# Sorting the edges of a graph layer: features one round later, four list buffers, and the second word's product on GpSimd

## The chip, the cores and the metric

The kernel runs on one core of a Trainium2 chip. The metric is the device time of one execution in microseconds (us). Five engines work side by side, each through its own queue in order: TensorE (PE), VectorE (DVE), ScalarE (ACT), GpSimd (POOL) and SyncE (SP). They wait for each other by semaphores.

## The reference

A graph layer and a layer of experts over 12500 nodes of 256 features. There are 212500 edges (src, dst, weight).

```python
x = x + A @ (layernorm(x) @ W) + b      # A: sum over the edges, weight * row dst into row src
xn = layernorm(x) * gamma + beta
x = x + sum over the two best of 8 experts of gate * (gelu(xn @ W1[e] + b1[e]) @ W2[e] + b2[e])
```

## The kernel before

**Stages.** First a sort puts each edge into the list of the 128-row tile (98 tiles) that its src belongs to. Beside it the features layernorm(x) @ W are computed. Then GpSimd gathers the features of each tile's edges (line 577), TensorE sums them by tile, and tokens are routed to experts, computed and collected.

**A sort round.** There are 32 rounds (k), of 52 columns of edges each, in 4 subrounds (s) of 13 columns. VectorE's sort_round (line 740) goes through these steps: the product of the ranks in PSUM with the digit mask (L744); the digit masks of round k+1 (L679 ranks_wanted, L685 ranks_weighted) with a reduction (L749) between them; the statistics of 500 rows of x in rounds 0 to 24 (L725, L731); the tile masks oh (L761, L766); at_slot (L774), which marks the slot of each edge in its list; and then M. M holds two words for each edge. The first word of M is at_slot times word 0 (L780), the second at_slot times word 1 (L782), each 128 x 2080 elements. M has a single buffer: the first word waits until the last placing matmul of the round before is done (s_main). After M stands scales0 (L737, L738).

**TensorE.** before(k+1) (L1253, L1255) makes the ranks of the next round. Then place (L1265) multiplies oh with M for each subround, 13 matmuls into one of two PSUM banks. In rounds 0 to 24 the features of the same round stand between: transpose_x (L1240) behind subrounds 0 and 2, feature_product (L1288) behind subrounds 1 and 3.

**ScalarE.** lists_out (line 1099) turns the result of each subround into list_at (L1106), where the list goes, and listed (L1108), the list; it then keeps the room (L1111, L1112). There are two buffers of list_at and listed. Before it writes one, it waits until the transfer of two lists earlier has landed (s_list_st). Behind the lists of subrounds 0 and 2 stands xT0_out (L1133), behind those of 1 and 3 features_out (L1141), which copies the features out of PSUM and stores them. norm0 (L1125) normalizes x at the start of a round, std0 (L1117) stands at its end.

**GpSimd.** append (L531) writes a list to edge_lists in HBM, an indirect DMA for each subround. It waits until the list is written, and until the append of two subrounds earlier has landed.

**SyncE.** Loads x for round k+2 once norm0 of round k is done (line 360), and behind each load writes three blocks of zeros to expert_in (line 363). When all lists have landed it loads them (line 386) and the gathers begin.

Of the kernel before, what the change touches and what calls it, by code (L numbers as in the profile page):

```python
# [6 lines left out]
f32 = mybir.dt.float32  # L7
bf16 = mybir.dt.bfloat16
i32 = mybir.dt.int32
ALU = mybir.AluOpType  # L10
# [66 lines left out]
def gnn_moe(nc, x, src, dst, edge_weight, gnn_W, gnn_b, gamma, beta, Wr, br, W1, b1_cols, W2, b2, out):  # L77
    P = 128
# [17 lines left out]
    RC = BC * SUBS  # L96
# [9 lines left out]
    FQ = SUBS // 4  # L106
# [45 lines left out]
    with ctx:  # L152
        def sb(name, shape, dt=f32):
            return ctx.enter_context(nc.sbuf_tensor(name, shape, dt))

        def sem(name):
            return ctx.enter_context(nc.semaphore(name))

        def sem2(name):
            return [sem(f"{name}{s}") for s in range(2)]  # L160
# [47 lines left out]
        listed = [sb(f"listed{s}", [P, 4 * SL], bf16) for s in range(2)]  # L208
        list_at = [sb(f"list_at{s}", [P, 1], i32) for s in range(2)]
# [47 lines left out]
        s_list_st = sem2("s_list_st")  # L257
# [77 lines left out]
        def _(sp):  # L335
# [43 lines left out]
            for s in range(2):  # L379
                sp.wait_ge(s_list_st[s], 16 * (ROUNDS * SUBS // 2))  # L380
# [123 lines left out]
        def _(pool):  # L504
# [20 lines left out]
            def append(n, h, first):  # L525

                hold(pool, s_lists, n + 1)
                if not first:

                    hold(pool, s_list_st[h], (n - h) * 8)  # L530
                q.indirect_dma_start(out=edge_lists, out_offset=bass.IndirectOffsetOnAxis(ap=list_at[h][0:TILES, 0:1], axis=0),  # L531
                                     in_=listed[h][0:TILES, :].bitcast(f32), in_offset=None,
                                     compute_op=ALU.bypass).then_inc(s_list_st[h], 16)
# [108 lines left out]
        def _(dve):  # L642
# [97 lines left out]
            def sort_round(k, s, first, last, feat):  # L740
# [41 lines left out]
                v.tensor_tensor(M[:, :, SL:2 * SL], at_slot, words_f[1][:, cols, None].broadcast_to([P, RC, SL]),  # L782
                                ALU.mult).then_inc(s_m, 1)
# [3 lines left out]
            assert ROUNDS0 % 2 == 1 and ROUNDS0 < ROUNDS  # L787
# [307 lines left out]
        def _(act):  # L1095
# [3 lines left out]
            def lists_out(n, h, first):  # L1099

                act.wait_ge(s_main, n + 1)
                if not first:

                    act.wait_ge(s_room, n - 1)
                    hold(act, s_list_st[h], (n - h) * 8)
                a.activation(list_at[h][0:TILES, :], room[h][0:TILES, :], ACT.Identity, scale=1.0 if h else -1.0,  # L1106
                             bias=list_base[0:TILES, h:h + 1])
                a.activation(listed[h][0:TILES, :].rearrange("p (s j f) -> p s j f", s=SL, j=2),  # L1108
                             ps[0:TILES, 4 + h, 0:4 * SL].rearrange("p (j s f) -> p s j f", j=2, f=2),
                             ACT.Copy).then_inc(s_lists, 1)  # L1110
# [34 lines left out]
            def sort_round(k, par, first, feat, feat_next):  # L1145
                if feat:
                    norm0(k, par, first)
                for s in range(SUBS):
                    lists_out(k * SUBS + s, s % 2, first and s < 2)
                    if feat and (s + 1) % FQ == 0:  # L1150
                        j = (s + 1) // FQ - 1
                        if j % 2 == 0:
                            xT0_out(k * 2 + j // 2, j // 2, first)
                        else:
                            features_out(k * 2 + j // 2, j // 2, first)
                if feat_next:
                    std0(k + 1)

            act.wait_ge(s_pool_const, 1)
            std0(0)  # L1160
            sort_round(0, 0, True, True, True)
            sort_round(1, 1, False, True, True)
            with act.Fori(1, ROUNDS0 // 2) as i:
                sort_round(i * 2, 0, False, True, True)
                sort_round(i * 2 + 1, 1, False, True, True)
            sort_round(ROUNDS0 - 1, 0, False, True, False)
            if ROUNDS > ROUNDS0 + 1:
                with act.Fori(ROUNDS0, ROUNDS - 1) as i:
                    sort_round(i, 0, False, False, False)
            sort_round(ROUNDS - 1, 1, False, False, False)  # L1170
# [65 lines left out]
        def _(pe):  # L1236
# [55 lines left out]
            def sort_round(k, par, first, last, feat):  # L1292

                if not last:
                    before(k + 1, False)
                pe.wait_ge(s_oh, k + 1)
                pe.wait_ge(s_m, k + 1)
                for s in range(SUBS):
                    place(k * SUBS + s, s, par, first and s < 2)
                    if feat and (s + 1) % FQ == 0:  # L1300
                        j = (s + 1) // FQ - 1
                        if j % 2 == 0:
                            transpose_x(k, j // 2)
                        else:
                            feature_product(k, j // 2)
# [3 lines left out]
            sort_round(0, 0, True, False, True)  # L1309
            sort_round(1, 1, False, False, True)  # L1310
            FP = ROUNDS0 // 2
            with pe.Fori(1, FP) as i:
                sort_round(i * 2, 0, False, False, True)
                sort_round(i * 2 + 1, 1, False, False, True)
            sort_round(ROUNDS0 - 1, 0, False, False, True)
            if ROUNDS > ROUNDS0 + 1:
                sort_round(ROUNDS0, 1, False, False, False)
                with pe.Fori(FP + 1, ROUNDS // 2 - 1) as i:
                    sort_round(i * 2, 0, False, False, False)
                    sort_round(i * 2 + 1, 1, False, False, False)  # L1320
                sort_round(ROUNDS - 2, 0, False, False, False)
# [153 lines left out]
```

## Time and profile before

| | |
|---|---|
| median of 3 runs | 3548.2 us (3543.5 to 3554.3) |
| profiled execution | 3545.84 us, its span 3544.1 us |
| sort, up to the load of the lists | 605.66 us |
| gathers and experts, until 3206 us | 2600 us |
| collecting, until the end | 338 us |

In the timeline a row gives the start in us, the length in us, the engine with line and operation, what is written and read, how many instructions are merged (x13), and in brackets the idle time of the engine just ahead of it with what ended it. In the rows of the windows the number in brackets behind each busy time is the number of instructions.

### The profile page before, as it was taken

To read this page: it belongs to the slowest core of one execution; us is meant where nothing else is said; L and a number is where in the kernel's file an instruction comes from. 1 tells how busy PE (TensorE), PEld (TensorE's weight loads), DVE (VectorE), ACT (ScalarE), POOL (GpSimd) and SP (SyncE) were. 2 spreads that over 40 slices of the span, in tenths; PEclk is the share of its full clock that TensorE was granted. 3 is DMA by queue.
4 is the path that set the end of the run, shared out by engine and by line. 5 is a ranking of instruction groups with operands and counts; after the bars stand their busy time and mean duration, and the time that the engine had idled before them with its cause. 6 is when DMAs were issued, how large, how long until landed. Compare 5 with 4: busy or idle time off the path is not lost.

```text
span 3544.1 us, 43996 instructions
## 1 busy us (share of the span) xinstructions
PE 2626.4 (74%) x13818; PEld 2245.9 (63%) x13818; DVE 1721.3 (49%) x4378; ACT 649.2 (18%) x1608; POOL 2363.8 (67%) x2396
## 2 busy tenths in 40 slices
PE   4888884344528778668886788849987799898886
PEld 3676674333427666557775677738776687787674
DVE  9888887433423443424444244433445344443444
ACT  1444431000001111111121111111211122121211
POOL 1333333777777777777777777777777777776566
PEclk8888887667768888789998899979998899999998
DMA  3444431333345665467664567546764676677998
GB/s 125 152 152 146 145 122 34 110 116 116 111 148 178 193 184 174 126 190 222 192 198 139 178 210 219 181 146 213 222 208 146 201 249 216 209 251 242 309 312 268
DMA packets 447750, 642.75 MB, mean 181 GB/s; under 512 B 71357, under 2 KB 343828, under 8 KB 447556
## 3 DMA queue, kind: packets, MB, share of 16 engines
q0 software_dynamic: 112288, 299.43, 28.0%
q1 hardware_dynamic: 280629, 287.82, 25.5%
q10 hardware_dynamic: 54638, 53.18, 4.4%
q8 instruction: 89, 1.46, 0.2%
q14 instruction: 106, 0.86, 0.1%
HBM read 489.49 MB, written 150.71 MB: 181 GB/s over the span
## 4 chain that ended last, share of the span: by engine, by line
POOL 56%; issue 20%; PE 10%; DMA 6%; DVE 5%; SPq 1%; ACT 1%; ACTq 0%; POOLq 0%; DVEq 0%
POOL U L577 51%; POOL expert_in L589 5%; DMA edge_lists<-listed,list_at 4%; PE ps L1255 3%; PE ps L1288 2%; PE ps L1407 2%; DMA U<-in_b_cols 1%; DVE U L1042 1%; PE ps L1265 1%; PE ps L1394 1%; PE ps L1253 1%; DVE U L782 0%; SPq L403 0%; DMA U<-expert_in 0%; POOL U L617 0%
## 5 line engine op out<-in xcount | busy, mean ns | idle before, releaser
L577 POOL DMA_INDIRECT U<-features,U x1862 | 1798.7, 966 | 573.6 <-issue 567.0
L1352 PE MATMUL ps<-U 128*128 128x256 f32 x3724 | 956.9, 421 | 633.4 <-DMA U<-features,U 633.2
L1352 PEld LDWEIGHTS ps<-U 128*128 128x128 f32 x3724 | 790.8, 214 | 787.5 <-DMA U<-features,U 607.3
L1407 PE MATMUL ps<-U 128*128 128x256 f32 x2464 | 572.3, 385 | 11.3 <-ACT U L1192 11.3
L1394 PE MATMUL ps<-U 128*128 128x256 f32 x2464 | 559.7, 379 | 4.9 <-DVE U L938 4.8
L1394 PEld LDWEIGHTS ps<-U 128*128 128x128 f32 x2464 | 465.5, 189 | 75.9 <-DVE U L938 9.5
L1407 PEld LDWEIGHTS ps<-U 128*128 128x128 f32 x2464 | 462.8, 193 | 78.8 <-ACT U L1192 16.7
L885 DVE TENSOR_SCALAR U<-iota_row,U 128x128 f32<-128x128 f32 x1862 | 487.4, 362 | 14.1 <-PE ps L1352 12.7
L1192 ACT ACTIVATE U<-ps,U 128x256 f32<-128x256 f32 x616 | 258.7, 472 | 1184.6 <-PE ps L1394 1184.6
L531 POOL DMA_INDIRECT edge_lists<-listed,list_at x128 | 182.5, 1425 | 419.3 <-issue 341.3
L938 DVE COPY U<-ps 128x512 f32<-128x512 f32 x154 | 106.3, 690 | 718.4 <-PE ps L1240 718.0
L945 DVE TENSOR_TENSOR U<-ps,U 128x512 f32<-128x512 f32 x154 | 106.4, 691 | 417.7 <-PE ps L1407 417.6
L617 POOL DMA_INDIRECT U<-expert_out,slot x196 | 189.1, 965 | 103.8 <-issue 54.8
L589 POOL DMA_INDIRECT expert_in<-U,slot x196 | 191.8, 979 | 76.0 <-issue 59.4
L1288 PE MATMUL ps<-Wg,U 128*125 128x256 f32 x400 | 134.5, 495 | 76.2 <-ACT U L1133 73.1
L1240 PE MATMUL ps<-ident,U 128*128 128x128 f32 (+1 forms) x1012 | 150.0, 278 | 42.1 <-DMA U<-in_b_cols 30.1
L1265 PE MATMUL ps<-U 128*98 128x162 bf16 x1664 | 149.4, 245 | 33.6 <-DVE U L782 28.6
L1265 PEld LDWEIGHTS ps<-U 128*98 128x98 bf16 x1664 | 139.0, 133 | 37.7 <-issue 34.2
L1240 PEld LDWEIGHTS ps<-ident,U 128*128 128x128 f32 (+1 forms) x1012 | 121.3, 146 | 60.5 <-DMA U<-in_b_cols 35.7
L1288 PEld LDWEIGHTS ps<-Wg,U 128*125 128x125 f32 x400 | 91.7, 240 | 101.2 <-ACT U L1133 84.9
L1255 PE MATMUL ps<-U,ones_bf 128*128 128x312 bf16 (+11 forms) x1536 | 149.7, 250 | 0.0
L1182 ACT ACTIVATE U<-ps 128x512 f32<-128x512 f32 x49 | 29.3, 599 | 655.1 <-PE ps L1240 655.1
(161 smaller groups left out, 1786.3 us busy)
## 6 DMA issues: line engine op xcount, KB each, us to landing
U<-in_W SPq DMA_DIRECT2D x230, 512.0 KB, 4.6
expert_in<-zeros SPq DMA_DIRECT2D x77, 512.0 KB, 6.4
U<-expert_in SPq DMA_DIRECT2D x154, 256.0 KB, 4.8
expert_out<-U ACTq DMA_DIRECT2D x154, 256.0 KB, 5.0
U<-features,U POOLq DMA_INDIRECT x1862
U<-in_b SPq DMA_DIRECT2D x115, 128.0 KB, 5.0
residual<-U SPq DMA_DIRECT2D x49, 256.0 KB, 4.9
U<-residual SPq DMA_DIRECT2D x49, 256.0 KB, 6.1
```

What stands on the lines that cost most here:

```text
L577: q.indirect_dma_start(out=gathered[:, s * CPT + c, :], out_offset=None, in_=features[:, :], in_offset=bass.IndirectOffsetOnAxis(ap=src_ro ...
L589: q.indirect_dma_start(out=expert_in[:, :], out_offset=bass.IndirectOffsetOnAxis(ap=slot[0:n, 2 * j + t, k:k + 1], axis=0), in_=tok_ring[0 ...
L617: q.indirect_dma_start(out=y_ring[0:n, 4 * r + 2 * t + k, :], out_offset=None, in_=expert_out[0:G0[part_of(j) + 1] * GT, :], in_offset=bas ...
L885: last = v.tensor_scalar(onehot_w[:, s * CPT + c, :], iota_row[:, :], row_f[:, u:u + 1], edge_wf[:, u:u + 1], ALU.is_equal, ALU.mult)
L1192: a.activation(hT[:, k, :], ps[:, HB + k // 2, GT * (k % 2):GT * (k % 2) + GT], ACT.Gelu, bias=b1g[:, h, k:k + 1]).then_inc(s_h, 1)
L1240: return nc.tensor.transpose(out_, in_, ident[0:n, 0:n])
L1255: last = mm(ps[:, s // PB, at + (c + 1) * HB_:at + BC * HB_].rearrange("p (c b) -> p c b", b=HB_), ones_bf[:, :], ohp[:, s * BC + c, None, ...
L1265: last = mm(ps[0:TILES, 4 + s % 2, 0:2 * MW], oh[par][:, s * BC + c, :], M_bf[:, s * BC + c, :], start=(c == 0), stop=(c == BC - 1))
L1288: last = mm(ps[0:R0, 7, D * t:D * t + D], xT0[h][:, t * KD + k, :], Wg[:, k, :], start=(k == 0), stop=(k == KD - 1))
L1352: last = mm(ps[:, AGG + s, 0:D], onehot_w[:, s * CPT + c, :], gathered[:, s * CPT + c, :], start=(c == 0), stop=(c == CPT - 1))
L1394: last = mm(ps[:, HB + k // 2, GT * (k % 2):GT * (k % 2) + GT], W1g[:, KD * h + j, k * P:(k + 1) * P], xT[:, j, :], start=(j == 0), stop=( ...
L1407: last = mm(ps[:, YB, j * D:(j + 1) * D], hT[:, k, j * P:(j + 1) * P], W2g[:, KH * h + k, :], start=(k == 0), stop=(k == KH - 1))
```

## The change

The sort of the new kernel runs as follows.

- There are four buffers (LB) of listed and list_at. ScalarE waits for the transfer of four lists earlier. GpSimd's append still waits for the landing of two subrounds earlier.
- The features of round k go through TensorE and ScalarE in round k+1: transposes behind subrounds 0 and 2, the first feature product behind subround 1, the second behind the ranks. norm0 stands behind the lists, std0 behind norm0.
- TensorE makes the ranks of round k+2 (before(k + 2)) behind the placing of round k.
- The second word of M is written by GpSimd (second_words), ahead of the appends of the round. VectorE's at_slot waits for the second word of the round before.

```diff
+        LB = 4
+        listed = [sb(f"listed{s}", [P, 4 * SL], bf16) for s in range(LB)]
+        list_at = [sb(f"list_at{s}", [P, 1], i32) for s in range(LB)]
 # GpSimd
+            def append(k, s):
+                b, same_side = s % LB, (s - 2) % LB
+                hold(pool, s_lists, k * SUBS + (s + 1))
+                if not (isinstance(k, int) and k == 0 and s < 2):
+                    hold(pool, s_list_st[same_side], k * (SUBS // LB * 16) + (s + 2) // LB * 16)
+            def second_words(k):
+                hold(pool, s_at, k + 1)
+                if not (isinstance(k, int) and k == 0):
+                    hold(pool, s_main, k * SUBS)
+                q.tensor_tensor(M[:, :, SL:2 * SL], at_slot, words_f[1][:, bass.ds(k * RC, RC), None].broadcast_to([P, RC, SL]),
+                                ALU.mult).then_inc(s_m, 1)
+            second_words(0)
             for s in range(SUBS):
-                append(s, s % 2, s < 2)
+                append(0, s)
             with pool.Fori(1, ROUNDS) as i:
+                second_words(i)
                 for s in range(SUBS):
-                    append(i * SUBS + s, s % 2, False)
+                    append(i, s)
 # VectorE, sort_round
+                if not first:
+                    dve.wait_ge(s_m, k)
                 v.tensor_tensor(in_pairs(at_slot), ...
-                v.tensor_tensor(M[:, :, SL:2 * SL], at_slot, words_f[1][:, cols, None].broadcast_to([P, RC, SL]),
-                                ALU.mult).then_inc(s_m, 1)
 # ScalarE
+                if not (isinstance(k, int) and n < LB):
+                    hold(act, s_list_st[b], k * (SUBS // LB * 16) + s // LB * 16)
             def std0(i):
                 act.wait_ge(s_var0, i + 1)
+                if not (isinstance(i, int) and i == 0):
+                    act.wait_ge(s_xn0, i)
+            def sort_round(k, par, features, normed, deviation):
                 for s in range(SUBS):
-                    lists_out(k * SUBS + s, s % 2, first and s < 2)
+                    lists_out(k, s)
+                    if features:
+                        m = (k - 1) * 2 + s // 2
+                        if s % 2 == 0:
+                            xT0_out(m, s // 2, isinstance(k, int) and k == 1)
+                        elif s == 1:
+                            features_out(m, 0, isinstance(k, int) and k == 1)
+                if normed:
+                    norm0(k, par, isinstance(k, int) and k == 0)
+                if deviation:
                     std0(k + 1)
+                if features:
+                    features_out((k - 1) * 2 + 1, 1, isinstance(k, int) and k == 1)
 # TensorE, sort_round
-                if not last:
-                    before(k + 1, False)
                 pe.wait_ge(s_oh, k + 1)
+                pe.wait_ge(s_m1, k + 1)
                 pe.wait_ge(s_m, k + 1)
                 for s in range(SUBS):
                     place(k * SUBS + s, s, par, first and s < 2)
+                    if features:
+                        if s % 2 == 0:
+                            transpose_x(k - 1, s // 2)
+                        elif s == 1:
+                            feature_product(k - 1, 0)
+                if not last:
+                    before(k + 2, False)
+                if features:
+                    feature_product(k - 1, 1)
```

## Rows read from the trace of the kernel before

**Rows 1.** Page, chain that ended last: shares of the span by line.
```profile
POOL U L577 51%; POOL expert_in L589 5%; DMA edge_lists<-listed,list_at 4%; PE ps L1255 3%; PE ps L1288 2%; PE ps L1407 2%; DMA U<-in_b_cols 1%; DVE U L1042 1%; PE ps L1265 1%; PE ps L1394 1%; PE ps L1253 1%; DVE U L782 0%; SPq L403 0%; DMA U<-expert_in 0%; POOL U L617 0%
```

**Rows 2.** Windows: stretch, length, busy by engine, granted clock, DMA share, GB/s.
```profile
314.50:332.40 17.90, 14.53 (x131) 12.29 (x130) 15.37 (x24) 7.32 (x25) 5.70 (x4) 0.90 0.42 140
...
511.55:526.67 15.12, 9.46 (x99) 8.66 (x97) 14.73 (x15) 2.10 (x12) 5.16 (x4) 0.84 0.03 9
```

**Rows 3.** Chain in order of time, a feature round: start, length, what.
```profile
316.05 5.89 DMA edge_lists<-listed,list_at
...
323.28 3.23 PE ps L1288 x8
```

**Rows 4.** Timeline of GpSimd: first appends of rounds 0, 24, 26, 31.
```profile
63.64 1.14 POOL L531 DMA_INDIRECT edge_lists<-listed,list_at  x1 [61.13 <-ACT listed L1108]
...
497.33 0.96 POOL L531 DMA_INDIRECT edge_lists<-listed,list_at  x1 [6.42 <-issue]
...
526.67 1.30 POOL L531 DMA_INDIRECT edge_lists<-listed,list_at  x1 [7.89 <-issue]
...
594.82 0.96 POOL L531 DMA_INDIRECT edge_lists<-listed,list_at  x1 [5.12 <-issue]
```

**Rows 5.** Timeline of VectorE in a round with features.
```profile
314.82 0.85 DVE L679 TENSOR_TENSOR U<-U 128x1352 bf16<-128x1352 bf16 x1
...
322.66 1.21 DVE L774 TENSOR_TENSOR U<-U 128x2080 bf16<-128x2080 bf16 x1
...
324.01 2.33 DVE L780 TENSOR_TENSOR U<-U 128x2080 f32<-128x2080 bf16 x1
...
326.25 2.32 DVE L782 TENSOR_TENSOR U<-U 128x2080 f32<-128x2080 bf16 x1
```

**Rows 6.** Timeline of VectorE in a round without features.
```profile
509.96 0.85 DVE L679 TENSOR_TENSOR U<-U 128x1352 bf16<-128x1352 bf16 x1
...
516.71 1.24 DVE L774 TENSOR_TENSOR U<-U 128x2080 bf16<-128x2080 bf16 x1
...
518.11 2.33 DVE L780 TENSOR_TENSOR U<-U 128x2080 f32<-128x2080 bf16 x1
```

**Rows 7.** Timeline of all engines: placing and lists of a round with features.
```profile
331.02 1.11 PE L1265 MATMUL ps<-U 128*98 128x162 bf16 x13
...
332.61 0.28 ACT L1108 ACTIVATE listed<-ps 98x160 bf16<-98x160 f32 x1
...
333.63 1.99 PE L1288 MATMUL ps<-Wg,U 128*125 128x256 f32 x8
...
333.91 0.96 POOL L531 DMA_INDIRECT edge_lists<-listed,list_at  x1 [6.75 <-issue]
...
335.17 1.44 POOL L531 DMA_INDIRECT edge_lists<-listed,list_at  x1 [0.30 <-issue]
...
336.52 0.27 ACTq L1143 DMA_DIRECT2D features<-U  x1
```

**Rows 8.** Timeline: an append beside the words of VectorE.
```profile
325.00 2.17 POOL L531 DMA_INDIRECT edge_lists<-listed,list_at  x1 [0.30 <-issue]
```

**Rows 9.** Timeline of TensorE: the placing of three rounds without features.
```profile
508.67 4.19 PE L1265 MATMUL ps<-U 128*98 128x162 bf16 x52 [1.03 <-issue]
...
522.91 6.62 PE L1265 MATMUL ps<-U 128*98 128x162 bf16 x52 [5.33 <-DVE U L782]
...
578.77 5.50 PE L1265 MATMUL ps<-U 128*98 128x162 bf16 x52 [3.83 <-issue]
```

**Rows 10.** Timeline of GpSimd at the start: two selects.
```profile
2.09 0.18 POOL L518 TENSOR_SCALAR_AFFINE_SELECT real_row<-ones 128x1 f32<-128x1 f32 x1
2.22 0.28 POOL L520 TENSOR_SCALAR_AFFINE_SELECT lower<-ones 128x128 f32<-128x128 f32 x1
```

**Rows 11.** DMA issues, 100 to 480 us, then 505 to 600 us.
```profile
edge_lists<-listed,list_at POOLq DMA_INDIRECT x84, 5.8
...
edge_lists<-listed,list_at POOLq DMA_INDIRECT x28, 2.5
```

More of the change, by code:

```diff
@@ L207, in gnn_moe @@
         words_f = [w.bitcast(f32) for w in (word0, word1)]
-        listed = [sb(f"listed{s}", [P, 4 * SL], bf16) for s in range(2)]
-        list_at = [sb(f"list_at{s}", [P, 1], i32) for s in range(2)]
+        LB = 4
+        listed = [sb(f"listed{s}", [P, 4 * SL], bf16) for s in range(LB)]
+        list_at = [sb(f"list_at{s}", [P, 1], i32) for s in range(LB)]
+        assert SUBS % LB == 0
         list_base = sb("list_base", [P, 2])
@@ L256, in gnn_moe @@
              "s_room").split())
-        s_list_st = sem2("s_list_st")
+        s_list_st = [sem(f"s_list_st{s}") for s in range(LB)]
         s_over, s_over_ps, s_flag = map(sem, "s_over s_over_ps s_flag".split())
@@ L377, in _ @@
                 zero_slots(n)
-            for s in range(2):
-                sp.wait_ge(s_list_st[s], 16 * (ROUNDS * SUBS // 2))
+            for s in range(LB):
+                sp.wait_ge(s_list_st[s], 16 * (ROUNDS * SUBS // LB))
             for s in range(2):
@@ L522, in _ @@
             pool.sem_inc(s_pool_const, 1)
[L525 to L533, printed above, removed]
-            pool.wait_ge(s_cleared, 16 * 3)
+            def append(k, s):
[3 more added lines that the diff above has]
+                    hold(pool, s_list_st[same_side], k * (SUBS // LB * 16) + (s + 2) // LB * 16)
+                q.indirect_dma_start(out=edge_lists, out_offset=bass.IndirectOffsetOnAxis(ap=list_at[b][0:TILES, 0:1], axis=0),
+                                     in_=listed[b][0:TILES, :].bitcast(f32), in_offset=None,
+                                     compute_op=ALU.bypass).then_inc(s_list_st[b], 16)
+            pool.wait_ge(s_cleared, 16 * 3)
+            def second_words(k):
[5 more added lines that the diff above has]
+            second_words(0)
             for s in range(SUBS):
-                append(s, s % 2, s < 2)
+                append(0, s)
             with pool.Fori(1, ROUNDS) as i:
+                second_words(i)
                 for s in range(SUBS):
-                    append(i * SUBS + s, s % 2, False)
+                    append(i, s)
             for s in range(2):
@@ L1097, in _, with lists_out @@
             act.wait_ge(s_zero, 1)
-            def lists_out(n, h, first):
+            def lists_out(k, s):
+                n, h, b = k * SUBS + s, s % 2, s % LB
                 act.wait_ge(s_main, n + 1)
-                if not first:
+                if not (isinstance(k, int) and n < 2):
                     act.wait_ge(s_room, n - 1)
-                    hold(act, s_list_st[h], (n - h) * 8)
-                a.activation(list_at[h][0:TILES, :], room[h][0:TILES, :], ACT.Identity, scale=1.0 if h else -1.0,
+                if not (isinstance(k, int) and n < LB):
+                    hold(act, s_list_st[b], k * (SUBS // LB * 16) + s // LB * 16)
+                a.activation(list_at[b][0:TILES, :], room[h][0:TILES, :], ACT.Identity, scale=1.0 if h else -1.0,
                              bias=list_base[0:TILES, h:h + 1])
-                a.activation(listed[h][0:TILES, :].rearrange("p (s j f) -> p s j f", s=SL, j=2),
+                a.activation(listed[b][0:TILES, :].rearrange("p (s j f) -> p s j f", s=SL, j=2),
                              ps[0:TILES, 4 + h, 0:4 * SL].rearrange("p (j s f) -> p s j f", j=2, f=2),
@@ L1167, in _ @@
[L1167 to L1170, printed above, removed]
+            sort_round(0, 0, False, True, True)
+            sort_round(1, 1, True, True, True)
+            FP = ROUNDS0 // 2
+            with act.Fori(1, FP) as i:
+                sort_round(i * 2, 0, True, True, True)
+                sort_round(i * 2 + 1, 1, True, True, True)
+            sort_round(ROUNDS0 - 1, 0, True, True, False)
@@ L1172, in stds @@
+            sort_round(ROUNDS0, 1, True, False, False)
+            with act.Fori(FP + 1, ROUNDS // 2) as i:
+                sort_round(i * 2, 0, False, False, False)
+                sort_round(i * 2 + 1, 1, False, False, False)
             def stds(p):
@@ L1290, in feature_product, with sort_round @@
                 last.then_inc(s_hw_ps, 1)
-            def sort_round(k, par, first, last, feat):
-                if not last:
-                    before(k + 1, False)
+            def sort_round(k, par, first, last, features):
                 pe.wait_ge(s_oh, k + 1)
+                pe.wait_ge(s_m1, k + 1)
                 pe.wait_ge(s_m, k + 1)
```

41 lines of the change are left out of this document (8 added, 33 removed).

## The prediction

> **What bounds the kernel now.** I read the chain of waits first [rows 1]: half of the span is GpSimd issuing the gathers of line 577, which start when the sort is over. The change touches only the sort, which lasts until about 605 us, so what is won or lost there moves everything behind it one for one; the gathers and the experts are as before. The sort's pace shows best in the start of the first append of each round on GpSimd [rows 4]: 63.64 us in round 0, 497.33 in round 24, 594.82 in round 31. That is 433.69 / 24 = 18.07 us for a round with features and 97.49 / 7 = 13.93 for one without. From round 0's append to round 31's it is 531.18 us.
>
> Two stages, two limits. In a round without features VectorE works 14.73 of 15.12 us [rows 2]: it is the bound. In a round with features it works 15.37 of 17.90, so something else ends last, and the chain in order of time names it [rows 3]: an append's transfer lands 5.89 us after its start, and only then the chain goes on to the second feature product. Between them stands ScalarE, which waits for the landing before it writes the third list and, behind that, the copy which the product reads; behind the product stand TensorE's rank matmuls of the next round. The landing takes 5.8 us over the feature rounds and 2.5 in the rounds after them [rows 11], where no zeros are written to expert_in.
>
> **Four buffers and features one round later.** ScalarE no longer waits for a landing (the buffer is free four lists later), the second feature product comes behind the rank matmuls, and the rank matmuls run a round ahead. This takes the stall of rows 3 off the path: by itself it would leave VectorE, at 15.4 us, as the bound, which would be worth 24 x (18.07 - 15.4) = 64 us. What is late next is decided by the other edit.
>
> **The second word on GpSimd.** VectorE loses 2.32 us a round [rows 5], GpSimd gains one product of 128 x 2080 f32. No row shows GpSimd doing arithmetic on two tensors. The nearest row is the moved instruction itself: 2.32 us on VectorE, which reads both inputs at once. If GpSimd reads them one after the other it takes twice that, 4.65 us, which I take. Below: an affine select of 128 columns takes 0.28 us and of one column 0.18 [rows 10], 0.8 ns a column, so 2080 columns are 1.8 us, two inputs 3.6 and with the start 3.8. Above: two reads and a write one after the other, 3 x 1.8 + 0.18 = 5.6. Each end is worth 31 x 0.9 = 28 us. The Trainium skill (GPSIMD Engine Reference, section Performance versus the Vector engine) speaks against the move, elementwise work of two inputs being about half as fast there, with 4.5 us for 2048 f32. No run here shows it yet; an estimate by that page is 4.6 us, and the sum would end 2 us earlier.
>
> What stands in GpSimd's queue matters more than its price. second_words(k+1) comes behind all four appends of round k, and place(k+1) needs its result, as M is a single buffer. So product, placing, list, appends and the next product form one ring. From the end E of one product, in a feature round:
> - 0.24 us to the first placing matmul (as long as the matmul at 522.91 [rows 9] came after VectorE's second word, which began 2.24 us behind the first [rows 5, 6] and ended at 522.67), and 2.89 from there to the first append (331.02 to 333.91 [rows 7]): E + 3.1. The second follows 1.26 later [rows 7]: E + 4.4.
> - The third placing stands behind the first feature product, and its list behind that product's copy out and store issue, which ended 336.79, 5.77 after the first matmul [rows 7]. Add 0.5 for the list copies and 1.0 from list to append (332.61 + 0.28 to 333.91): the third append is ready at E + 7.5. The landing of the first comes before that (3.1 + 2.5 to 3.4). Even the old 5.8 would put it at E + 8.9. The fourth list follows 1.3 later: ready at E + 8.8.
> - VectorE meanwhile, counted from L679 (which I put at E): at_slot at E + 7.84 to 9.05, the first word at E + 9.2 to 11.5 [rows 5]. An append that starts under such a product of two SBUF tensors waits for its end, as the last append of nearly each feature round does: that at 325.00 ran 2.17 us, to 327.17, 0.83 after the first word's end at 326.34 [rows 5, 8], where one with a free way took 0.96 [rows 7]. So the third append ends at 9.05 + 0.83 = 9.9 when it meets at_slot, the fourth starts 0.30 later under the first word and ends at 11.5 + 0.83 = 12.35.
> - 0.35 more, and the next product starts at E + 12.7 and ends at E + 17.35. VectorE alone needs 15.4 - 2.3 = 13.1 us, so it is not the bound.
>
> The Trainium skill (SBUF — State Buffer, section Who interferes with whom) says that a VectorE instruction with two SBUF inputs and a GpSimd instruction that reads SBUF exclude each other for their whole length. The append in rows 8 agrees for one side. By that rule L679 would wait for E, as placed above; without it VectorE would run up to 3 us ahead, and the ring, which is longer, would stay.
>
> In a round without features TensorE idles over 5 us before placing, and the matmuls then run at the lower level of the clock: 52 take 6.62 us instead of 4.19 [rows 9]. The first append comes 3.76 us after the first matmul (522.91 to 526.67 [rows 4, 9]) instead of 2.89, at E + 4.0; the third at E + 7.2, under at_slot (E + 6.75 to 7.97 [rows 6]), so it ends at 8.8; the fourth meets the first word (E + 8.15 to 10.5 [rows 6]) and ends at 11.3; the product starts at 11.65 and ends at 16.3. That is 2.4 us a round more than before: GpSimd takes 4.65 us in line where VectorE took 2.32.
>
> **The sum.** Round 0's interval 16.3, 25 intervals with features (round 1 to 25, the features being one round late) x 17.35 = 433.75, five without x 16.3 = 81.5: 531.55 us against 531.18. Round 0's own product adds 4.65 - 2.32 = 2.3. In all +2.7 us on the profiled execution's 3545.84: 3548.5. The median of the runs stands 2.4 above that execution, so 3551; I say 3550. About 64 us are won by one edit and lost by the other.
>
> The other costs are nothing here: std0's wait for s_xn0 is behind norm0 on ScalarE itself; at_slot's wait for s_m is met 7 us before at_slot; the zeros and loads on SP's queue follow norm0, which moves behind the lists, so they run while nothing waits for an append; the feature store on ScalarE's queue has the stretch from the second feature product to the next list. If that cover were gone, a landing of 5.8 would cost what rival 4 says.
>
> **The rivals.**
> 1. Slower: TensorE's clock. It is busy 14.53 us of a feature round [rows 2], with a second feature product of 3.23 us [rows 3] where the first takes 1.99 [rows 7], so 13.3 us at full clock; of 17.35 some 4 are idle, most of it right before placing. After 3.83 us idle 52 matmuls took 5.50 us, after 1.03 they took 4.19 [rows 9]. If placing then delays the third append by over 1.6 us, past E + 9.2, it falls under the first word too: it ends at 12.35, the fourth at 13.6, the product at 13.95 + 4.65 = 18.6. 25 x 1.25 = 31 us: 3582. Against it: that second feature product, too, follows idle time, and at 3.23 us it ran at the lower level only in part.
> 2. Faster: both late appends slip ahead of the first word. The fourth, ready at E + 8.8, needs the third gone before at_slot starts at 7.84 (the third is ready 0.3 us before that). Then the fourth ends at 9.9 and the product starts when the first word ends, at 11.55: 16.2 us, 25 x -1.15 = -29: 3521. For it: the margin is a few tenths. Against it: any delay on TensorE closes it.
> 3. GpSimd's product is not what I take: at 3.8 us 3524, at 5.6 us 3580. If it costs no more than on VectorE (2.3 us), the ring takes 15.0 us and without features 14.0: 3548.5 - 31 x 2.35 = 3476, 3478 on the median.
> 4. The change doesn't remove the stall: the third append still waits on GpSimd itself for the landing of the first. With a landing of 5.9 that is E + 9.3, under the first word: as in rival 1, 3582.
>
> **How the numbers follow.** The forecast's own case (17 to 18 us a feature round, 3540 to 3568) 0.35; rivals 1 and 4 together 0.25; rival 2 0.22; a product under 3.5 us 0.10; one over 5 us 0.08. The range 3505 to 3595 leaves out most of the short product and the tail where low clock and a long product come together. A measurement can tell about 0.3%, 10.6 us: below 3537.6 is faster, above 3558.8 slower. Faster: rival 2, the short product and an edge of the forecast, 0.33. Same: the middle of the forecast, 0.29. Slower: rivals 1 and 4, the long product and the forecast's upper edge, 0.38.
>
> **What would show it.** In the profile after: no wait of ScalarE at list_at for a DMA; a group of GpSimd products at 3.8 to 5.6 us each; first appends 17.35 us apart with features and 16.3 without; the fourth append ending 0.8 us after the first word; VectorE idle for several us a round, TensorE released by GpSimd. If first appends stand 15.5 us apart or less, or VectorE has no idle time, the ring is not the bound and the prediction is wrong by over 40 us.

## The result and the profile after

The changed kernel takes 3538.7 us, the median of 17 runs, against 3548.2 us. The ratio is 0.9972, its interval 0.9962 to 0.9982: some 9.5 us faster, where 3550 had been forecast. That is inside the range, but on the other side of no change. The profiled execution of the changed kernel took 3551.62 us (its span 3549.9), which is 12.9 above the median. Most of that excess seems to lie behind the first gather, where the change touches nothing: from there to the end it has 3549.9 - 597.76 = 2952 us, where the same stretch took 2933 in the kernel before and 2930 to 2946 in the experiments below. No other run of this kernel left a trace, so this is not shown beyond doubt.

In the new kernel append is L533, second_words L544, at_slot L790, the first word L796, ranks_wanted L692, the placing L1289, the product of the ranks L757, list_at and listed L1123 and L1125, the gathers L590.

The page: the chain that ended last, by line, and two groups (busy us and mean ns | idle time before them and its releaser). They answer to [rows 1].

```profile
POOL U L590 51%; POOL expert_in L602 5%; PE ps L1431 3%; POOL U L544 2%; PE ps L1289 2%; DMA U<-in_b_cols 2%; DMA edge_lists<-listed,list_at 2%; DVE U L1056 1%; PE ps L1418 1%; POOL edge_lists L533 1%; PE ps L1264 1%; PE ps L1312 1%; DVE U L757 0%; POOL U L630 0%; ACT U L1145 0%
...
L1289 PE MATMUL ps<-U 128*98 128x162 bf16 x1664 | 173.4, 269 | 113.7 <-POOL U L544 113.7
...
L544 POOL TENSOR_TENSOR U<-U 128x2080 f32<-128x2080 bf16 x32 | 122.7, 3834 | 54.6 <-DVE U L790 53.9
```

The gathers bound the kernel as before. In the sort's part of the chain the landing of the lists has gone from 4% to 2%, and GpSimd's product and appends have come in. All the idle time that ends ahead of a placing matmul, 113.7 us, is ended by GpSimd's product. Its 32 instructions take 3.83 us on average.

The timeline of GpSimd: the first appends of rounds 0, 1, 26 and 31, and the first gather. They answer to [rows 4].

```profile
64.69 1.16 POOL L533 DMA_INDIRECT edge_lists<-listed,list_at  x1 [3.62 <-ACT listed L1125]
...
81.32 1.50 POOL L533 DMA_INDIRECT edge_lists<-listed,list_at  x1 [3.87 <-issue]
...
508.61 0.99 POOL L533 DMA_INDIRECT edge_lists<-listed,list_at  x1 [3.15 <-issue]
...
582.87 0.99 POOL L533 DMA_INDIRECT edge_lists<-listed,list_at  x1 [4.01 <-issue]
...
597.76 1.03 POOL L590 DMA_INDIRECT U<-features,U  x1 [6.59 <-DVEq L886]
```

A round with features takes (508.61 - 81.32) / 25 = 17.09 us (18.07 before; forecast 17.35), one without (582.87 - 508.61) / 5 = 14.85 (13.93 before; forecast 16.3). From the first append of round 0 to that of round 31 it is 518.18 us (531.18 before; forecast 531.55). The first gather starts at 597.76 us; before it started at 610.93. So the sort is 13.2 us shorter in these two traces; the medians of the whole kernel are 9.5 apart.

The windows, 300 to 460 us (length, busy by engine, granted clock, DMA share, GB/s); they answer to the first of [rows 2].

```profile
300.00:460.00 160.00, 132.98 (x1219) 118.37 (x1218) 151.41 (x209) 67.16 (x240) 88.94 (x47) 0.90 0.51 165
```

The waits, 81.32 to 491.75 us (total, times, longest):

```profile
ACT list_at L1123 <- PE ps L1289: 131.6, 64, 7.2
...
PE ps L1289 <- POOL U L544: 71.9, 24, 5.7
...
POOL edge_lists L533 <- DMA edge_lists<-listed,list_at: 39.1, 10, 5.5
```

ScalarE no longer waits for a landing anywhere: the stall of [rows 3] is gone. GpSimd itself waits for one in 10 places. And the DMA issues of 100 to 480 us show that a list now lands 6.6 us after its issue (5.8 in [rows 11]; the median of 89):

```profile
edge_lists<-listed,list_at POOLq DMA_INDIRECT x89, 6.6
```

**Three kinds of rounds.** The timeline of all engines through rounds 14 to 16, which repeat over the feature rounds:

```profile
295.38 4.07 DVE L751 SCALAR_TENSOR_TENSOR small<-small 125x4 f32<-125x4 f32 x1
...
295.73 3.68 POOL L544 TENSOR_TENSOR U<-U 128x2080 f32<-128x2080 bf16 x1
...
302.55 0.99 POOL L533 DMA_INDIRECT edge_lists<-listed,list_at  x1 [3.14 <-issue]
...
308.72 1.21 DVE L790 TENSOR_TENSOR U<-U 128x2080 bf16<-128x2080 bf16 x1
...
309.05 1.70 POOL L533 DMA_INDIRECT edge_lists<-listed,list_at  x1 [4.25 <-DMA edge_lists<-listed,list_at]
...
310.07 2.33 DVE L796 TENSOR_TENSOR U<-U 128x2080 f32<-128x2080 bf16 x1
...
311.06 2.17 POOL L533 DMA_INDIRECT edge_lists<-listed,list_at  x1 [0.30 <-issue]
...
313.25 3.68 POOL L544 TENSOR_TENSOR U<-U 128x2080 f32<-128x2080 bf16 x1
...
314.40 3.26 DVE L692 TENSOR_TENSOR U<-U 128x1352 bf16<-128x1352 bf16 x1
...
317.16 1.99 PE L1289 MATMUL ps<-U 128*98 128x162 bf16 x13 [4.55 <-POOL U L544]
...
320.93 0.99 POOL L533 DMA_INDIRECT edge_lists<-listed,list_at  x1 [4.00 <-issue]
...
326.54 2.32 DVE L796 TENSOR_TENSOR U<-U 128x2080 f32<-128x2080 bf16 x1 [0.68 <-PE ps L1289]
...
326.95 2.74 POOL L533 DMA_INDIRECT edge_lists<-listed,list_at  x1 [1.69 <-ACT listed L1125]
...
330.00 0.96 POOL L533 DMA_INDIRECT edge_lists<-listed,list_at  x1 [0.30 <-issue]
...
330.98 3.67 POOL L544 TENSOR_TENSOR U<-U 128x2080 f32<-128x2080 bf16 x1
...
334.89 1.13 PE L1289 MATMUL ps<-U 128*98 128x162 bf16 x13 [2.54 <-POOL U L544]
...
343.75 2.33 DVE L796 TENSOR_TENSOR U<-U 128x2080 f32<-128x2080 bf16 x1
...
344.98 1.93 POOL L533 DMA_INDIRECT edge_lists<-listed,list_at  x1 [0.30 <-issue]
```

The ring is there as drawn: product, placing, lists, appends, product, with the next product 0.02 us behind the last append. The products of rounds 14, 15 and 16 and the next one start 17.52, 17.73 and 15.95 us apart. All times below are counted from the end E of a round's product.

- **Round 16** is the forecast's own case. The last append ends at E + 12.26 (344.98 + 1.93 = 346.91, less 330.98 + 3.67 = 334.65; forecast 12.35), 0.83 us behind VectorE's first word, which ends at 346.08, E + 11.43.
- **Round 14** has the same order, but VectorE comes later. Its scales0 (L751), which takes 0.16 us with no product beside it, stands until 299.45 beside the product that ends at E = 299.41, and the work of the round starts only then. So the first word ends at 312.40, E + 12.99, and the last append 0.83 behind it, at 313.23, E + 13.82. The third append's wait for the landing of the first, until 309.05, adds nothing: it starts under at_slot (L790) and ends at 310.75, and the fourth would have waited for the end of the first word in any case.
- **Round 15** is rival 1 of the prediction. TensorE idled for 4.55 us, and the first subround of the placing takes 1.99 us, near twice the 1.11 of [rows 7]. The granted clock from 317.16 to 319.15 is 0.50, so it is at the lower of TensorE's two levels, 1.2 in place of 2.4 GHz. The third list is late, its append falls under the first word (326.95, 2.74 us long), and the fourth ends at 330.96, E + 14.03.

In all three the last append waits for VectorE's first word, directly or behind the third. And VectorE can't go ahead: ranks_wanted (L692) ends at E + 0.73 in rounds 15 and 16, behind the product. So VectorE lies in the ring too. Round 16 adds up as product 3.67, then 0.73 to the end of ranks_wanted, 10.70 of VectorE's work up to the end of the first word, 0.83 to the end of the append and 0.02: 15.95 us.

### The profile page after: what moved, and what is told of

It is laid out like the page before. It is cut to its first block, busy times and chain, and to the rows that moved or that the text cites. A ratio compares the mean times of both kernels' runs of the same rounds, so it can differ in the third digit from the quotient of the medians.

```text
span 3549.9 us, 44177 instructions
## 1 busy us (share of the span) xinstructions
PE 2618.4 (74%) x13818; PEld 2252.6 (63%) x13818; DVE 1740.5 (49%) x4346; ACT 644.7 (18%) x1608; POOL 2495.5 (70%) x2428
## 3 DMA queue, kind: packets, MB, share of 16 engines
q1 hardware_dynamic: 280629, 287.82, 25.5%
## 4 chain that ended last, share of the span: by engine, by line
POOL 59%; issue 22%; PE 7%; DVE 4%; DMA 4%; ACT 1%; SPq 1%; POOLq 0%; ACTq 0%; DVEq 0%
POOL U L590 51%; POOL expert_in L602 5%; PE ps L1431 3%; POOL U L544 2%; PE ps L1289 2%; DMA U<-in_b_cols 2%; DMA edge_lists<-listed,list_at 2%; DVE U L1056 1%; PE ps L1418 1%; POOL edge_lists L533 1%; PE ps L1264 1%; PE ps L1312 1%; DVE U L757 0%; POOL U L630 0%; ACT U L1145 0%
## 5 line engine op out<-in xcount | busy, mean ns | idle before, releaser
L590 POOL DMA_INDIRECT U<-features,U x1862 | 1800.5, 967 | 573.6 <-issue 567.0
L899 DVE TENSOR_SCALAR U<-iota_row,U 128x128 f32<-128x128 f32 x1862 | 487.0, 368 | 13.2 <-PE ps L1376 11.8
L533 POOL DMA_INDIRECT edge_lists<-listed,list_at x128 | 187.2, 1463 | 224.1 <-issue 129.2
L1289 PE MATMUL ps<-U 128*98 128x162 bf16 x1664 | 173.4, 269 | 113.7 <-POOL U L544 113.7
L1289 PEld LDWEIGHTS ps<-U 128*98 128x98 bf16 x1664 | 161.2, 150 | 127.8 <-issue 124.4
L544 POOL TENSOR_TENSOR U<-U 128x2080 f32<-128x2080 bf16 x32 | 122.7, 3834 | 54.6 <-DVE U L790 53.9
L1279 PE MATMUL ps<-U,ones_bf 128*128 128x312 bf16 (+11 forms) x1536 | 139.3, 240 | 0.0
L1279 PEld LDWEIGHTS ps<-U,ones_bf 128*128 128x128 bf16 x1536 | 122.1, 99 | 18.8
```

Source lines behind the costliest of these rows:

```text
L544: q.tensor_tensor(M[:, :, SL:2 * SL], at_slot, words_f[1][:, bass.ds(k * RC, RC), None].broadcast_to([P, RC, SL]), ALU.mult).then_inc(s_m, 1)
L590: q.indirect_dma_start(out=gathered[:, s * CPT + c, :], out_offset=None, in_=features[:, :], in_offset=bass.IndirectOffsetOnAxis(ap=src_ro ...
L899: last = v.tensor_scalar(onehot_w[:, s * CPT + c, :], iota_row[:, :], row_f[:, u:u + 1], edge_wf[:, u:u + 1], ALU.is_equal, ALU.mult)
L1279: last = mm(ps[:, s // PB, at + (c + 1) * HB_:at + BC * HB_].rearrange("p (c b) -> p c b", b=HB_), ones_bf[:, :], ohp[:, s * BC + c, None, ...
L1289: last = mm(ps[0:TILES, 4 + s % 2, 0:2 * MW], oh[par][:, s * BC + c, :], M_bf[:, s * BC + c, :], start=(c == 0), stop=(c == BC - 1))
```

## The experiments

The theory: the ring on GpSimd's queue sets the round, the product lies in it with all of its 3.67 us, and what the other edits win is mostly lost to GpSimd's product. The rivals: VectorE, which GpSimd's product locks out; the appends' place behind the product; the clock. The kernel before, timed on the same chip, took 3551.9 us beside experiments 1, 3, 5 and 6, 3557.8 beside 2, 4 and 7, and 3550.8 beside 8. So ratios are compared.

**1. The second word back on VectorE**, all else as changed.

```diff
-            second_words(0)
...
-                second_words(i)
...
+                v.tensor_tensor(M[:, :, SL:2 * SL], at_slot, words_f[1][:, cols, None].broadcast_to([P, RC, SL]),
+                                ALU.mult).then_inc(s_m, 1)
```

> The changed kernel with the second word of M back on VectorE, directly behind the first; features one round later and four list buffers stay. Theory (the ring product, placing, lists, appends, next product on GpSimd's queue sets the pace, 17.06 us a round with features and 14.85 without): with no product in the queue VectorE is the bound, 15.5 us with features and 13.9 without, so round 0 to round 31 takes 25 x 15.5 + 6 x 13.9 = 471 us instead of 518, and the kernel about 3492 us. Rival (the features' new order brings nothing, something else holds rounds at 17 us): within 10 us of the changed kernel, 3530 to 3550.

Measured: 3495.2 us, ratio 0.9835 (0.9814 to 0.9856). From the first append of round 0 to that of round 31: 534.79 - 63.65 = 471.1 us. The windows of this kernel:

```profile
300.00:460.00 160.00, 139.00 (x1350) 123.61 (x1348) 157.27 (x225) 72.79 (x258) 51.24 (x42) 0.96 0.54 174
```

VectorE works 157.27 of 160 us: it is the bound. So the other edits alone win 57 us by the times of that chip (64 had been reckoned), and the word on GpSimd takes back 0.9972 - 0.9835 = 1.4%, some 48 us. The traces agree: the first gather starts at 549.83 us here, 47.9 earlier than in the changed kernel.

**2. The list buffers alone.** The kernel before with LB = 4 and append and lists_out as in the change; features in their own round, the word on VectorE.

```diff
+        LB = 4
+        listed = [sb(f"listed{s}", [P, 4 * SL], bf16) for s in range(LB)]
...
+                b, same_side = s % LB, (s - 2) % LB
...
+                    hold(act, s_list_st[b], k * (SUBS // LB * 16) + s // LB * 16)
```

> The kernel before with four list buffers and nothing else: features in their own round, both words on VectorE. Theory (the stall of the kernel before is ScalarE at the list buffer, in front of the copy that the second feature product reads): rounds with features fall from 18.07 to 15.5 to 16 us, 3490 to 3505. Rival (it takes the features a round later as well): 17 us a round or more, 3525 to 3550.

Measured: 3503.3 us, ratio 0.9842 (0.9819 to 0.9864), which by the times can't be told from experiment 1. VectorE works here, too, nearly without a pause:

```profile
300.00:460.00 160.00, 139.38 (x1316) 122.79 (x1313) 154.22 (x224) 71.70 (x249) 60.68 (x41) 0.95 0.54 174
```

So two more buffers carry most of the gain. From the first append of round 0 to that of round 31 it is 545.65 - 63.81 = 481.8 us here, 531.2 before and 471.1 in experiment 1: 49 of 60 us. The other 11 come with the features and ranks in their new places; they stand on one trace of each kernel, as the times are too coarse to show them.

**3. The word on GpSimd alone.** The kernel before with second_words as in the change.

```diff
+            second_words(0)
...
+                second_words(i)
...
-                v.tensor_tensor(M[:, :, SL:2 * SL], at_slot, words_f[1][:, cols, None].broadcast_to([P, RC, SL]),
-                                ALU.mult).then_inc(s_m, 1)
```

> The kernel before with only the second word moved to GpSimd; features in their own round and two list buffers as before. Theory: in the old order a round with features waits for the landing of an append anyway, its last append ended some 5 us before the next placing, and a product of 3.7 us fits there, so rounds with features stay near 18.1 us; rounds without lose 1 us or so each: 3548 to 3565 us. Rival (VectorE's 2.3 us count): 20 to 60 us faster than before.

Measured: 3580.7 us, ratio 1.0080 (1.0063 to 1.0097): slower, which the expectation missed. The timeline of all engines at the end of a feature round (append L531, product L542, first word L794, scales0 L749, norm0 L1137, placing L1277):

```profile
354.31 2.33 DVE L794 TENSOR_TENSOR U<-U 128x2080 f32<-128x2080 bf16 x1
...
357.77 0.96 POOL L531 DMA_INDIRECT edge_lists<-listed,list_at  x1 [0.30 <-issue]
...
358.75 3.68 POOL L542 TENSOR_TENSOR U<-U 128x2080 f32<-128x2080 bf16 x1
...
359.50 2.96 DVE L749 SCALAR_TENSOR_TENSOR small<-small 125x4 f32<-125x4 f32 x1
...
362.58 2.08 ACT L1137 ACTIVATE U<-U,small 125x256 f32<-125x256 f32 x4 [3.33 <-DVE small L749]
...
362.67 1.13 PE L1277 MATMUL ps<-U 128*98 128x162 bf16 x13
```

I had thought that the old chain through the landing would hide the product. It doesn't: the late appends end after the first word, the product starts behind them, and placing (362.67) behind the product. Also an instruction of four elements a partition, scales0, lasts 2.96 us beside the product, and ScalarE's norm0 waits for it. A round with features takes (518.77 - 64.82) / 24 = 18.91 us, one without 15.31; before they took 18.07 and 13.93, so the sum is 24 x 0.84 + 7 x 1.38 = 30 us, and 28.8 were measured.

**4. The product twice**, all else as changed.

```diff
+                                ALU.mult).then_inc(s_twice, 1)
+                hold(pool, s_twice, k + 1)
+                q.tensor_tensor(M[:, :, SL:2 * SL], at_slot, words_f[1][:, bass.ds(k * RC, RC), None].broadcast_to([P, RC, SL]),
                                 ALU.mult).then_inc(s_m, 1)
```

> The changed kernel with GpSimd's product made twice in each round, the second behind the first. It is free-standing 3.67 us. Theory (the product lies in the ring that sets the pace): each of 31 intervals grows by 3.7 to 4 us, 31 x 3.8 = 118 us, 3657 us. Rival (GpSimd has slack and VectorE or TensorE sets the pace): under 30 us more.

Measured once: 3676.7 us beside 3557.8 of the kernel before. GpSimd's timeline of one round:

```profile
310.82 3.67 POOL L545 TENSOR_TENSOR U<-U 128x2080 f32<-128x2080 bf16 x1
314.67 4.07 POOL L548 TENSOR_TENSOR U<-U 128x2080 f32<-128x2080 bf16 x1 [0.18 <-POOL U L545]
```

The second product adds 0.18 + 4.07 = 4.25 us, and a feature round goes from (456.14 - 81.32) / 22 = 17.04 us to (557.98 - 87.47) / 22 = 21.39, both from round 1 to 23: 4.35 more, somewhat above the 3.7 to 4 expected. The product lies in the ring with its whole length, and nothing hides it.

**5. TensorE kept busy.** 40 matmuls more behind the second feature product, of which nothing is read; all else as changed.

```diff
                     feature_product(k - 1, 1)
+                    for _ in range(40):
+                        mm(ps[:, 6, 0:128], lower_bf[:, :], ones_bf[:, :], start=True, stop=True)
```

> The changed kernel with 40 matmuls of 128 columns more behind the second feature product of each round, into a PSUM bank that nobody reads then, so that TensorE idles some 2 us less before placing. Theory (the rounds of 18.4 and 16.9 us are those in which placing runs at the lower level of the clock after idle time and the late appends fall under VectorE's first word): all rounds with features come to 16 us, 25 x 1.1 = 27 us less, 3511. Rival (the pattern of three rounds comes from the transfers or from GpSimd): no change or, as the matmuls stand in the way, some us more.

Measured: 3513.2 us, ratio 0.9887 (0.987 to 0.9903). The windows, then the timeline of one round:

```profile
300.00:460.00 160.00, 148.55 (x1647) 134.13 (x1646) 154.53 (x210) 69.64 (x248) 92.67 (x49) 0.99 0.56 182
```

```profile
319.83 1.13 PE L1289 MATMUL ps<-U 128*98 128x162 bf16 x13 [0.75 <-POOL U L544]
...
328.48 0.96 POOL L533 DMA_INDIRECT edge_lists<-listed,list_at  x1 [2.13 <-DMA edge_lists<-listed,list_at]
328.68 2.32 DVE L796 TENSOR_TENSOR U<-U 128x2080 f32<-128x2080 bf16 x1
...
330.79 1.03 POOL L533 DMA_INDIRECT edge_lists<-listed,list_at  x1 [1.35 <-DMA edge_lists<-listed,list_at]
...
331.85 3.68 POOL L544 TENSOR_TENSOR U<-U 128x2080 f32<-128x2080 bf16 x1
```

With work added, the kernel is faster. The granted clock is 0.99 in place of 0.90, each placing takes 1.1 us a subround, and from round 4 to 22 nearly every round takes 15.95 us, the forecast's own case. So the lower clock after TensorE's idle time is what makes two rounds of three longer: round 15 directly, round 14 by way of ScalarE. In round 16 TensorE idles for 2.54 us before placing, and the granted clock is 0.71 from 334.65 to 340.62. The lists come late, and with them norm0, std0 behind it (346.02) and VectorE's scales0, which then meets the next product: it lasts 4.06 us in every third round of the changed kernel from 142 to 449 us, and 0.16 to 0.17 in every round from 90 us on here.

By the ratios this costs 0.9972 - 0.9887 = 0.85%, some 30 us; by the traces 23, as the first gather starts at 574.79 us in place of 597.76. The waits for a landing are still there, and end before the first word does. Of the 48 us that experiment 1 finds, 23 to 30 are the clock's; 18 to 25 are left for the ring at its best, 15.95 us a round with features against VectorE's 15.6 in experiment 1, and 15.0 against 13.9 without.

**6. The late appends behind the next product.** GpSimd's order is product of round k+1, then appends 2 and 3 of round k, then 0 and 1 of round k+1.

```diff
                 second_words(i)
-                for s in range(SUBS):
+                for s in range(2, SUBS):
+                    append(i - 1, s)
+                for s in range(2):
                     append(i, s)
```

> The changed kernel with GpSimd's queue in another order: the product of round k+1 stands ahead of the third and fourth append of round k. Theory (the product waits for appends in its own queue): the product starts when VectorE's at_slot and the placing are done, rounds with features fall from 17.06 to about 15.3 us, without from 14.85 to about 13.8, 25 x 1.8 + 6 x 1 = 50 us less: 3490. Rival (VectorE is the bound, held up by the product: its first product of two SBUF tensors takes 3.3 us instead of 0.85 while GpSimd multiplies): no change, 3530 to 3550.

Measured: 3512.6 us, ratio 0.9885 (0.9868 to 0.9902). By the starts of the products a feature round takes (468.84 - 72.29) / 24 = 16.52 us and one without 13.31; in the changed kernel these are 17.21 and 14.68. The appends did stand in the way, but only 0.9972 - 0.9885 = 0.87%, some 31 us, came back (25.5 by the start of the first gather, 572.29), less than I expected. The timeline (scales0 L755), and the windows:

```profile
286.00 2.33 DVE L800 TENSOR_TENSOR U<-U 128x2080 f32<-128x2080 bf16 x1
286.29 5.56 POOL L544 TENSOR_TENSOR U<-U 128x2080 f32<-128x2080 bf16 x1 [1.03 <-DVE U L794]
...
288.45 3.42 DVE L755 SCALAR_TENSOR_TENSOR small<-small 125x4 f32<-125x4 f32 x1
```

```profile
300.00:460.00 160.00, 134.11 (x1241) 119.27 (x1239) 158.31 (x211) 69.83 (x243) 104.56 (x50) 0.92 0.55 174
```

The product now meets the first word: it starts 0.29 us behind that word's start and lasts 5.56 us, and scales0 then stands 3.42 us beside it. VectorE is full with 158.31 of 160 us, of which some 3.3 a round are this standing. The rival, VectorE locked out, holds from here on.

**7. The same, with VectorE's order turned**, so that what stands beside the product reads PSUM or one input: the product of the ranks, the reduction and the statistics come first, scales0 and the digit masks behind them.

```diff
+                dve.wait_ge(s_prod, k + 1)
+                v.tensor_reduce(word_f, prod, AX.X, ALU.add).then_inc(s_word_f, 1)
+                if feat:
+                    stats0(k, s)
+                if scaled:
+                    scales0(k - 1)
                 if not last:
                     ranks_wanted(k + 1, 1 - s)
-                dve.wait_ge(s_prod, k + 1)
-                v.tensor_reduce(word_f, prod, AX.X, ALU.add).then_inc(s_word_f, 1)
...
                 if not last:
                     ranks_weighted(k + 1, 1 - s)
...
-                if feat:
-                    stats0(k, s)
...
-                if feat:
-                    scales0(k)
```

> As e3_late_appends_behind_product, and VectorE's round in another order: behind the first word come the product with the ranks (one input from PSUM), the reduction, the statistics and only then scales0 of the round before and the two digit masks, so that no instruction with two SBUF inputs meets GpSimd's product. Theory (in e3 VectorE is the bound because scales0 stands 3.4 us behind the product): VectorE needs some 13.1 us with features and 12 without and the ring placing, first word, product some 13.5; 25 x 13.8 + 6 x 12.4 = 419 us from round 0 to 31 where the changed kernel takes 518, 3440 us. Rival (VectorE was not the bound in e3, TensorE and its clock are): 16 us a round stay, 3505 to 3520.

Measured: 3508.9 us, ratio 0.9859 (0.9842 to 0.9875). The expectation missed by over 60 us. VectorE is freed as meant:

```profile
300.00:460.00 160.00, 133.83 (x1282) 118.23 (x1281) 132.60 (x213) 70.78 (x250) 100.06 (x51) 0.96 0.57 183
```

But a feature round is still (461.17 - 69.21) / 24 = 16.33 us by the products' starts. That is the rival's number (16 us a round, 3505 to 3520), though the granted clock is 0.96, so the clock it names is not shown to be the reason. My reading then was a ring longer than I had seen: placing, then the first word (M is a single buffer), an append beside it, then the product. Experiment 8 tests it.

**8. The same, with two buffers of M.**

```diff
-                    hold(pool, s_main, k * SUBS)
+                    hold(pool, s_main, (k - 1) * SUBS)
...
-                    dve.wait_ge(s_main, k * SUBS)
+                    dve.wait_ge(s_main, k * SUBS - SUBS)
```

> As e8_vectore_order, with two buffers of M, so that the first word and GpSimd's product of round k+1 no longer wait for the placing of round k. Theory (in e8 a round is placing at 8 us, first word 2.3, an append in the way 0.9 and the product 3.7, one behind the other, while VectorE was busy 132.6 us of 160): with the placing out of that ring TensorE with some 13.3 us or VectorE with 13.1 is the bound; 25 x 14 + 6 x 12.3 = 424 us from round 0 to 31, 3445 us. Rival (GpSimd's queue itself: appends that wait for landings and for VectorE's products, 5.6 us of product): 15.5 us a round stay, about 3500.

Measured: 3507.9 us, ratio 0.9891 (0.9872 to 0.9909), no better than experiment 7. A feature round takes (459.07 - 68.86) / 24 = 16.26 us, nearer to the 15.5 of the rival there than to the 14 of the theory. So the single buffer of M was not what held the round. The timeline:

```profile
304.18 1.41 DVE L753 BATCH_NORM_STATS2 small<-U 125x6 f32<-125x256 f32 x4 [2.27 <-DMA U<-in_x]
...
308.72 1.35 POOL L534 DMA_INDIRECT edge_lists<-listed,list_at  x1 [4.11 <-DMA edge_lists<-listed,list_at]
...
312.72 5.55 POOL L545 TENSOR_TENSOR U<-U 128x2080 f32<-128x2080 bf16 x1 [0.87 <-DVE U L807]
```

VectorE now waits for the load of x, GpSimd for landings, and the product runs 5.55 us, as it starts just behind the first word (312.42). Which of these three holds the round at 16.3 was not separated, and stays open.

No kernel with the word on GpSimd came under ratio 0.985. Experiments 5 to 8 beat the changed kernel too, but by the ratios none is ahead of experiments 1 and 2, which leave the word on VectorE. Experiment 7 can't be told from them by the times; in the traces the first gather of experiment 1 is the earliest (549.83 us, against 558.67 to 574.79 in experiments 5 to 8).

## Why the prediction was wrong

- **The bound, right.** The gathers start when the sort is over, 13.2 us earlier.
- **The stall that the other edits remove, right.** Reckoned at 64 us with VectorE as what is late next; measured 57 (experiment 1), with VectorE at 157 of 160. Experiment 2 adds that the buffers alone do most of it.
- **The ring, right in the main.** Experiment 4: 4.25 us more product make 4.35 us more round. TensorE is released by GpSimd; at the full clock the first append comes at E + 3.14 (3.1 forecast), and the last one ends at E + 12.26 in the forecast's own case (12.35).
- **"If GpSimd reads them one after the other it takes twice that, 4.65 us, which I take": the step that failed.** The product takes 3.67 us, 1.6 times VectorE's 2.33 us and not twice. Over 31 rounds this is 30 us, enough to turn the sign. The lower bound of 3.8 that I built from the selects [rows 10] was added up wrongly, as its 1.8 us for one input already holds the start. Rightly it is 0.10 / 127 = 0.79 ns a column, 1.64 us for 2080 columns, and 2 x 1.64 + 0.18 = 3.46 us; 3.67 lies just above it. The Trainium skill (GPSIMD Engine Reference, section Performance versus the Vector engine) has half the speed as well; the row of L544 differs, and decides here.
- **"0.35 more, and the next product starts":** 0.02.
- **All feature rounds in one case, wrong.** I gave 0.25 to the case in which both late appends fall past the first word, and counted it for all rounds or none. One round in three is that case, by the clock (14.03; 13.6 forecast for it). Another is late by VectorE (13.82), which no rival has.
- **"The other costs are nothing here: std0's wait for s_xn0 ...", wrong.** With std0 behind norm0 and the lists, scales0 meets the product in every third round, and the round that follows is 1.57 us longer.
- **"VectorE alone needs 15.4 - 2.3 = 13.1 us, so it is not the bound", half right.** Its work alone is not, but it starts behind the product and lies in the ring up to the first word. So the sign "VectorE idle for several us a round" did not come: it was idle for 8.6 of 160 us.
- **"The zeros and loads ... run while nothing waits for an append" and "The landing of the first comes before that", wrong.** A landing took 6.6 us where I put 2.5 to 3.4, and 10 appends of the feature rounds waited for one. The third append, put at E + 7.5, came at E + 9.64 in round 14 and at E + 8.89 in experiment 5, so rival 2 had no room. By experiment 5 this costs little as long as the wait ends before the first word does.

How these make the sum. A feature round was put at 17.35. Take off 0.98 for the product, 0.33 for the gap and 0.09 for the late append: 15.95, which is what one round of three takes. Add for the other two (17.52 - 15.95 + 17.73 - 15.95) / 3 = 1.12: 17.07, measured 17.09. A round without features was put at 16.3; less 0.98 and 0.33 it is 15.0, measured 14.85. Over the sort that is -35 us for 25 rounds from the first terms, +28 from the long rounds, and -7 for the five without features: -14, and the measured 518.18 stands 13.4 below 531.55. The sign was lost through the price of one instruction. That the result is still so near is luck: the long rounds, which the sum did not hold, gave most of that error back.

## What to carry to other kernels

When an instruction is moved to an engine with idle time, look at what its queue already holds and who waits for it there: here GpSimd was busy for 49.57 of 160 us before (300 to 460 us), and the product still lay with its whole length in a ring. Take the edits apart before keeping them: two more buffers alone win 1.6%, and with the moved word only 0.3% is left. Look also at what the moved instruction shuts out: VectorE's work stood behind GpSimd's product. And TensorE's idle time before placing cost 23 to 30 us here by the granted clock that followed.

## What the runs showed of the hardware

- GpSimd's product of two tensors, 128 x 2080, bf16 and f32 to f32, takes 3.67 us when it has a free way, and 5.56 in experiment 6, where it starts under a VectorE product of two SBUF tensors: at 286.29 + 5.56 = 291.85 it ends 3.52 us after that word's end at 288.33, so it did nearly all its work behind it.
- The other way round VectorE stands: ranks_wanted, which took 0.85 us in [rows 5], takes 3.26 at 314.40 and ends at 317.66, 0.73 us behind the product's end. Over 100 to 440 us the 20 of them have this mean (VectorE by line, busy us and mean ns):

```profile
L692 DVE TENSOR_TENSOR U<-U 128x1352 bf16<-128x1352 bf16 x20 | 52.1, 2607 | 0.0
```

- An instruction of four elements a partition is hit as hard: scales0 takes 0.16 us with a free way, 3.42 in experiment 6, and 4.07 at 295.38, where by the rows it even starts 0.35 us ahead of the product. All three agree with the Trainium skill (SBUF — State Buffer, section Who interferes with whom): a VectorE instruction with two SBUF inputs and a GpSimd one that reads SBUF exclude each other for their whole length. Appends behave in the same way here, 2.17 us at 311.06 against 0.96 to 0.99 with a free way.
- 40 matmuls that nobody reads, behind TensorE's work of each round, raised the granted clock of the stretch from 0.90 to 0.99 and made the kernel 0.85% faster. The idle time before placing was 0.75 us with them, and 2.54 and 4.55 in rounds 16 and 15 without.
